# Expert tiles inside the attention batches, a shared ring of score banks, and products on a tile of zeros

## The diff under test

The order of the steps becomes an explicit list of ranks, in which the steps of the tiles (`g_...`) stand among those of the batches. Four plans, made after batches 7, 11, 14 and 15, hand out slots 0-8, 9-16, 17-22 and 23-39; the first three take only full tiles of 128 rows that have arrived. By rank, the stores of 19 tiles stand before the last batch's scatter. Padding is split over three queues. PSUM becomes a ring of three banks for first scores, second scores and tiles, one bank for maxima, one for small products, one for products with zeros, and the two output banks as before. Each score product, tanh and exp of the second attention covers 512 columns (one bank) instead of 1024; the exp of the first attention still covers 1024. After each of 12 first-score products and 16 maximum products comes one matmul of a tile of zeros with 256 columns, whose result nobody reads.

```diff
+WARM = 1
+RINGS = {'s': 3, 'm': 1, 'p': 1}
+RING_OF = dict(a="p", b="s", d_mx="m", d="p", e="s", p="p", g="s")
+PLANS = [(7, 0, 9), (11, 9, 17), (14, 17, 23), (15, 23, SLOTS)]
...
-        scores1 = psum("scores1", [P, 1024])
-        scores2 = psum("scores2", [P, 1024])
-        peaks = psum("peaks", [P, 512])
-        prep = psum("prep", [P, 512])
+        ring = {k: [psum(f"ring_{k}{j}", [P, 512]) for j in range(count)] for k, count in RINGS.items()}
+        warm = psum("warm", [P, 512])
...
+        def bank(name, n):
+            k = ring_of(name)
+            return ring[k][turn[name, n] % RINGS[k]]
...
+            def claim(name, n):
+                k = ring_of(name)
+                before = turn[name, n] - RINGS[k]
+                if before >= 0:
+                    user, at = turns[k][before]
+                    wait(pe, READER[user][0], at, READER[user][1])
+
+            def w(n, j):
+                if n == 0 and j == 0:
+                    pe.wait_ge(s_p.sem, s_p.upto(0, "blank"))
+                for _ in range(WARM):
+                    nc.tensor.matmul(warm[:, 0:256], blank[:, 0:P], blank[:, 0:256], start=True, stop=True)
...
-            def b_tanh(n, u):
-                act.wait_ge(b_t.sem, b_t.upto(n, f"sc{u}"))
+            def b_tanh(n, w):
+                u, j = w // 2, w % 2
+                act.wait_ge(b_t.sem, b_t.upto(n, f"sc{w}"))
                 wait(act, c_t, n - 1, f"pv{u // 3 * 2 + 1}")
-                nc.scalar.activation(p1[:, u], scores1[:], ACT.Tanh, scale=float(ISQ / CAP)).then_inc(b_s.sem, 1)
+                nc.scalar.activation(p1[:, u, j * 512:(j + 1) * 512], bank(f"b_sc{w}", n)[:], ACT.Tanh,
+                                     scale=float(ISQ / CAP)).then_inc(b_s.sem, 1)
...
-                nc.scalar.activation(p2[:, u], scores2[:], ACT.Exp, scale=float(ISQ)).then_inc(e_s.sem, 1)
+                nc.scalar.activation(p2[:, u, j * 512:(j + 1) * 512], bank(f"e_sc{w}", n)[:], ACT.Exp,
+                                     scale=float(ISQ)).then_inc(e_s.sem, 1)
...
+            def g_row(s):
+                k = plan_of(s)
+                sp.wait_ge(r_v.sem, r_v.upto(k, "row"))
+                if s == PLANS[k][1]:
+                    last = PLANS[k][0]
+                    for n in (last - 1, last):
+                        wait_turn(sp, rows_out[n % 2], n, 2, 16 * T)
...
+                nc.vector.tensor_tensor(full[:], over(cnt[:], TOK // P),
+                                        const["steps" if final else "ends"].rearrange("p (e k) -> p e k", e=E),
+                                        ALU.is_gt).then_inc(r_v.sem, 1)
...
+            def q_act(n):
+                act.wait_ge(r_v.sem, r_v.upto(LAST, "pad"))
+                for e in range(3, 6):
+                    at = act.value_load(padpos[0:1, e:e + 1], min_val=0, max_val=E * REGION - P)
+                    act.dma_start(routed[bass.ds(at, P), :], padrow[:, :]).then_inc(pads_out[1], 16)
```

More of the change, by code:

```diff
@@ L59, in constants @@
         steps=rows(np.tile(np.arange(TOK // P) * P, (E, 1))),
+        ends=rows(np.tile(np.arange(TOK // P) * P + P - 1, (E, 1))),
         upto=rows(e[None, :] <= e[:, None]),
@@ L82, in upto, with __init__ @@
         return n * len(self.names) + self.names.index(name) + 1
+class PlanSteps:
+    def __init__(self, sem, names, after, before):
+        self.sem = sem
+        self.names = [names.split() + after.split() for _ in PLANS[:-1]] + [before.split() + names.split()]
+    def upto(self, k, name):
+        return sum(len(names) for names in self.names[:k]) + self.names[k].index(name) + 1
 def wait(eng, steps, n, name):
@@ L157 @@
[L157 to L161, removed]
+WARM = 1
+RINGS = {'s': 3, 'm': 1, 'p': 1}
+RING_OF = dict(a="p", b="s", d_mx="m", d="p", e="s", p="p", g="s")
+PLANS = [(7, 0, 9), (11, 9, 17), (14, 17, 23), (15, 23, SLOTS)]
+LAST = len(PLANS) - 1
+ONLY = dict(p_bT=(0,), p_bTc=(0,), p_plan=tuple(last for last, *_ in PLANS), q_sp=(B - 1,), q_act=(B - 1,), q_pool=(B - 1,))
@@ L164, in batch_order, with ring_of, plan_of @@
+def ring_of(name):
+    return RING_OF.get(name[:4]) or RING_OF[name[0]]
+def plan_of(s):
+    return next(k for k, (_, lo, hi) in enumerate(PLANS) if lo <= s < hi)
 def batch_order():
-    steps = [(BATCH_AT[n] + at[PART[n]], name, n) for name, *at in SEQ for n in range(B)]
+    steps = [(rank, name, n) for name, ranks in ORDER.items()
+             for n, rank in zip(ONLY.get(name, range(len(ranks))), ranks)]
     return [(name, n) for _, name, n in sorted(steps)]
@@ L277, in post_ln_block @@
         pos = sb("pos", [P, 2, T], I32)
+        fr = sb("fr", [P, E + 1])
+        fdiff = sb("fdiff", [P, E])
+        given = sb("given", [P, E + 1])
+        taken = sb("taken", [P, E])
+        took = sb("took", [P, E])
+        leap = sb("leap", [P, E])
+        slotc = sb("slotc", [P, SLOTS])
+        slotf = sb("slotf", [P, SLOTS])
         cnt = sb("cnt", [P, E])
@@ L304, in post_ln_block @@
         t_idx = sb("t_idx", [P, 4], I32)
-        ps_hT = [scores1[:, 512 * j:512 * j + P] for j in range(2)]
-        ps_up = [scores2[:, 512 * j:512 * j + FF] for j in range(2)]
-        ps_down = [out1[:, 0:D], out2[:, 0:D]]
         o = 0
@@ L332, in post_ln_block @@
         a_p = steps("a_p", "rms stack")
-        b_t = steps("b_t", "sc0 sc1 sc2 sc3 sc4 sc5")
-        b_s = steps("b_s", "tanh0 exp0 tanh1 exp1 tanh2 exp2 tanh3 exp3 tanh4 exp4 tanh5 exp5")
+        b_t = steps("b_t", " ".join(f"sc{j}" for j in range(12)))
+        b_s = steps("b_s", " ".join(f"tanh{j}" for j in range(12)))
+        b_x = steps("b_x", "exp0 exp1 exp2 exp3 exp4 exp5")
         b_p = steps("b_p", "mask0 mask1 mask2 mask3 mask4 mask5")
@@ L347, in post_ln_block @@
         d_w = steps("d_w", "qT kT")
-        n_v = steps("n_v", "nm")
         d_p = steps("d_p", "stack")
         m_t = steps("m_t", MAXES)
-        m_v = steps("m_v", MAXES)
-        e_t = steps("e_t", " ".join(f"sc{j}" for j in range(8)))
-        e_s = steps("e_s", " ".join(f"exp{j}" for j in range(8)))
+        m_v = steps("m_v", MAXES + " nm")
+        e_t = steps("e_t", " ".join(f"sc{j}" for j in range(16)))
+        e_s = steps("e_s", " ".join(f"exp{j}" for j in range(16)))
         f_t = steps("f_t", "pv0 pv1 pv2 pv3 ob oT y hT gate rank")
@@ L357, in post_ln_block @@
         f_p = steps("f_p", "rstd sum id")
-        r_v = steps("r_v", "padf pad cnt full ntile below csum jump passed e pjump r row e7 es")
-        pads_out = sem("pads_out")
+        r_v = PlanSteps(sem("r_v"), "dist fdiff full ntile below jump csum leap passed pjump e r e7 first es row", "given taken took fr", "padf pad")
+        pads_out = [sem(f"pads_out{j}") for j in range(3)]
         tile_in = [sem(f"tile_in{j}") for j in range(8)]
@@ L408, in post_ln_block, with bankh @@
         order = batch_order()
-        PREP_READ = dict(a_xT=(a_s, "xT"), a_qkv=(a_v, "in"), a_qT=(a_w, "qT"), a_kT=(a_w, "kT"), d_xT=(d_s, "xT"),
-                         d_qkv0=(d_v, "qkv0"), d_qkv1=(d_v, "qkv1"), d_qT=(d_w, "qT"), d_kT=(d_w, "kT"), d_mT=(n_s, "mT"))
-        turns = [step for step in order if step[0] in PREP_READ]
-        turn_before = dict(zip(turns[1:], turns))
+        READER = dict(a_xT=(a_s, "xT"), a_qkv=(a_v, "in"), a_qT=(a_w, "qT"), a_kT=(a_w, "kT"), d_xT=(d_s, "xT"),
+                      d_qkv0=(d_v, "qkv0"), d_qkv1=(d_v, "qkv1"), d_qT=(d_w, "qT"), d_kT=(d_w, "kT"), d_mT=(n_s, "mT"),
+                      p_bT=(bias_s, "x"), g_hT=(hT_s, "x"), g_up=(relu_s, "x"), g_down=(z_v, "z"))
+        READER.update({f"b_sc{j}": (b_s, f"tanh{j}") for j in range(12)})
+        READER.update({f"e_sc{j}": (e_s, f"exp{j}") for j in range(16)})
+        READER.update({f"d_mx{j}": (m_v, f"max{j}") for j in range(16)})
+        turns = {k: [step for step in order if step[0] in READER and ring_of(step[0]) == k] for k in RINGS}
+        turn = {step: j for k in RINGS for j, step in enumerate(turns[k])}
+        def bank(name, n):
+            k = ring_of(name)
+            return ring[k][turn[name, n] % RINGS[k]]
+        def bankh(name, n):
+            return bank(name, n)[:].bitcast(F16)
         def pipeline(parts):
@@ L421, in numbered @@
                 parts[f"{stem}{j}"] = lambda n, j=j: part(n, j)
[L423 to L427, removed]
         block = ctx.enter_context(nc.Block())
@@ L462, in _ @@
                 sp.dma_start(dst, src).then_inc(weights_in, 16)
-            pipeline(dict(a_load=a_load, d_m=d_m))
-            for j in range(2):
-                sp.wait_ge(rows_out[j], 16 * T * B // 2)
-            sp.wait_ge(pads_out, 16 * E)
-            sp.wait_ge(idle_rows, 16 * IDLE)
-            sp.wait_ge(r_v.sem, r_v.upto(0, "es"))
-            def load_rows(s):
+            def g_row(s):
[5 more added lines that the diff above has]
+                        wait_turn(sp, rows_out[n % 2], n, 2, 16 * T)
+                    if last == B - 1:
+                        sp.wait_ge(pads_out[0], 16 * 3)
```

(211 more changed lines are left out.)

304 lines of the change are left out of this document (164 added, 140 removed), and 173 rows, old and new, of tables (ORDER, SEQ).

## The computation

```python
x = layernorm(x + attn(x))            # 16 heads of 8, 4 key heads, RMS norm, rope
#   scores = tanh(q k / sqrt(8) / 50) * 50, causal, softmax, y @ w_o
hn = layernorm(x) * g1 + b1
x = x + softmax(q k / sqrt(8)) v @ wo + bo   # 16 heads of 8, not causal
hn2 = layernorm(x) * g2 + b2
idx = argmax(hn2 @ gate_w + gate_b)          # one of 8 experts
y = relu(hn2 @ w1[idx] + b1[idx]) @ w2[idx] + b2[idx]
x = layernorm(x + y)
```

## Where the time went without the edit

| what | value |
|---|---|
| median of 3 runs (lowest, highest) | 805.69 us (803.34, 808.22) |
| profiled execution, its span | 804.07 us, 802.3 us |
| granted TensorE clock, mean | 0.798 |
| busy: TensorE, VectorE, ScalarE, GpSimd | 605.2, 493.0, 433.8, 462.3 us |
| last scatter of a batch's rows starts | 663.9 us |
| chain that ended last | PE 49%, issue 17%, DVE 16%, POOL 8%, ACT 5% |

### Profiler output for the unedited kernel

One profiled execution on the slowest core, in us unless ns is written; L12 is line 12 of the kernel. 1 busy time (PEld: TensorE's weight loads), 2 busy tenths in 40 slices (PEclk: granted clock), 3 DMA queues, 4 the chain that ended last, 5 costly groups with the idle time before them and its releaser, 6 DMA issues.

```text
span 802.3 us, 15029 instructions
## 1 busy us (share of the span) xinstructions
PE 605.2 (75%) x5065; PEld 324.1 (40%) x5065; DVE 493.0 (61%) x1397; ACT 433.8 (54%) x650; POOL 462.3 (58%) x492
## 2 busy tenths in 40 slices
PE   1365667989888899988888898878788560688883
PEld 0133323343443444434344353433433230677773
DVE  1235566686778887778788888576655322245443
ACT  1555265674758667576775866654324310455652
POOL 4566655576667586756776576460311115388875
PEclk9986757787798887889879878696566565899997
DMA  6201000000000000000000000000000002555560
GB/s 159 79 1 63 7 1 8 1 9 1 22 8 16 15 9 22 21 1 23 1 22 15 8 15 2 16 15 1 15 0 15 14 14 88 159 175 177 176 184 17
DMA packets 27324, 31.94 MB, mean 40 GB/s; under 512 B 6970, under 2 KB 18912, under 8 KB 27248
## 3 DMA queue, kind: packets, MB, share of 16 engines
q1 hardware_dynamic: 22896, 22.29, 9.6%
q0 software_dynamic: 3200, 7.51, 2.6%
q10 hardware_dynamic: 1152, 1.17, 0.5%
HBM read 22.24 MB, written 9.11 MB: 39 GB/s over the span
## 4 chain that ended last, share of the span: by engine, by line
PE 49%; issue 17%; DVE 16%; POOL 8%; ACT 5%; SPq 2%; DMA 1%; another core or an unknown queue 1%; POOLq 0%; ACTq 0%; DVEq 0%
PE out L675 9%; PE peaks L639 7%; DVE mx L995 6%; PE scores L740 5%; PE out L749 4%; PE scores L661 3%; PE prep L611 3%; POOL rs L1148 3%; PE scores L546 2%; ACT p L770 2%; PE out L559 2%; POOL stack L1151 2%; PE out L572 2%; PE prep L510 2%; PE out L583 2%
## 5 line engine op out<-in xcount | busy, mean ns | idle before, releaser
L995 DVE TENSOR_REDUCE mx<-peaks 128x2 f32<-128x512 f32 x256 | 176.2, 688 | 97.2 <-PE peaks L639 93.4
L801 ACT ACTIVATE p<-scores 128x1024 f32<-128x1024 f32 x128 | 131.0, 1023 | 59.8 <-PE scores L661 59.1
L639 PE MATMUL peaks<-kc,qs 32*128 32x256 f16 x512 | 119.5, 321 | 41.2 <-DVE mx L995 37.2
L1167 POOL TENSOR_SCALAR_AFFINE_SELECT p<-p 128x512 f32<-128x512 f32 (+1 forms) x96 | 78.6, 832 | 88.7 <-ACT p L774 88.6
L770 ACT ACTIVATE p<-scores 128x1024 f32<-128x1024 f32 x96 | 98.0, 1020 | 47.1 <-PE scores L546 46.0
L1148 POOL TENSOR_TENSOR rs<-ms,small 128x40 f32<-128x40 f32 x16 | 108.4, 6773 | 20.7 <-DVE ms L887 20.6
L774 ACT ACTIVATE p<-p 128x1024 f32<-128x1024 f32 x96 | 101.6, 1058 | 1.7
L675 PE MATMUL out<-p,v 128*32 128x256 f32 x1024 | 97.3, 517 | 0.0
L1151 POOL TENSOR_SCALAR stack<-stack 128x256 f16<-128x256 f16 (+1 forms) x96 | 66.2, 710 | 42.6 <-DVE stack L980 40.0
L661 PE MATMUL scores<-qs,kc 32*128 32x256 f16 x512 | 70.2, 342 | 21.0 <-ACT p L801 16.1
L639 PEld LDWEIGHTS peaks<-kc,qs 32*128 32x128 f16 x512 | 30.9, 98 | 116.4 <-DVE mx L995 93.5
(11 more groups left out here) (137 smaller groups left out, 1065.0 us busy)
## 6 DMA issues: line engine op xcount, KB each, us to landing
w_up<-in_L_ffn_w SPq DMA_DIRECT2D x40, 256.0 KB
t_row<-routed_rows SPq DMA_DIRECT2D x40, 132.0 KB, 2.1
xs<-in_L_attn_x SPq DMA_DIRECT2D x16, 128.0 KB, 2.2
routed_rows<-padrow SPq DMA_DIRECT2D x8, 132.0 KB, 1.9
qs<-mT SPq DMA_DIRECT2D x64, 2.0 KB
out<-t_y,t_idx POOLq DMA_INDIRECT x40, 2.6
b_down<-in_L_ffn_b SPq DMA_DIRECT2D x1, 512.0 KB, 5.1
routed_rows<-row,pos POOLq DMA_INDIRECT x32
```

The lines of the kernel that those rows point to most:

```text
L639: mm = nc.tensor.matmul(peaks[:, g * S:(g + 1) * S], qs2[32 * i:32 * i + 32, n % 2, 2 * k + g, t * P:(t + 1) * P], kc2[32 * i:32 * i + 32, ...
L801: nc.scalar.activation(p2[:, u], scores2[:], ACT.Exp, scale=float(ISQ)).then_inc(e_s.sem, 1)
L995: nc.vector.tensor_reduce(mx2[:, t, i, 2 * k:2 * k + 2], peaks[:].rearrange("p (g s) -> p g s", g=2), X, ALU.max).then_inc(m_v.sem, 1)
L1167: nc.gpsimd.affine_select(out=w, in_=w, compare_op=ALU.is_ge, fill=0.0, base=0, pattern=[[0, w.shape[1]], [1, P]], channel_multiplier=-1). ...
```

## On the chip

Run time went up by 1.1%.

The changed kernel takes 817.32 us (median of 13 runs, 809.17 to 828.07) against 805.69 us before: ratio 1.0113, 95% interval 1.0081 to 1.0144. It is slower by about 1%; 705 us was forecast, and the range ended at 755. Some of its executions were disturbed and took longer; the ratio leaves them out (the median of the others is 814.91 us).

A forecast was written before the change was run, and what follows sets the result against it. The prediction took two stages to set the time: batches in which no engine is full, then 40 expert tiles alone. It summed 630 us for the batches and 75 behind the last scatter to 705 us, range 665 to 755.

The forecast's parts named there:

- zero products: In TensorE's gaps in the batches: expected to lift the clock above 0.83; 28 cost at most 9 us per batch.
- the batch stage: All batches up to the last scatter: 630 us instead of 664, from products running ahead and a higher clock.
- products that run ahead: Batch stage: three score banks let products run ahead of ScalarE; no size of its own.
- The tail: Behind the last scatter: 75 us in place of 138, 21 tiles in 55 us and about 20 for the rest.
- Halving the scores: ScalarE in the batches: 512 columns about 650 ns, 0.28 us more per pair, 3.9 us per batch, with 10 us free.
- The way to slower: Batch stage: clock does not rise, zero products (up to 144 us) and tiles (45) add over 75: about 815 us; slower 0.06.

## Looking back

### Why the prediction was wrong

**The main cause: the new fixed order of the batch steps.** Two kernels that differ in that list alone take 799.05 and 852.97 us, 53.9 us apart. That order makes a batch 38.3 us long instead of 33.55. Both have the tiles behind the batches, no zero products, halved scores and a ring of four banks. The longer batches cost 15 x 4.8 = 72 us; the new order starts the batches 14 us earlier (its first maxima are done at 109.6 instead of 123.5 us) and so gets some of it back. The step that failed is the batch stage of the prediction, 630 us: it took the pace of the batches over from the kernel before and added improvements to it; it gave the new list no price at all, though the diff replaced the place of every step on every engine.

**How the order costs.** TensorE does the same products and waits 4.2 us per batch in either order; the same work keeps it busy 34.1 us instead of 29.3, at a mean granted clock of 0.72 instead of 0.84 (1.2 and 2.4 GHz are the two levels behind that mean). Busy time times clock is 24.6 us both times, so by these rows the lower clock accounts for the whole 4.8 us per batch. In the trace of the changed kernel TensorE waits on VectorE from 265 to 275 us (busy 4.25 and 4.08 of 5 us, the longest wait 0.92 us), and then runs 15 us at half clock without a gap:

```profile
265.00:270.00 5.00, 4.25 (x42) 2.51 (x35) 4.62 (x14) 1.65 (x2) 5.00 (x10) 0.86 0.00 0
270.00:275.00 5.00, 4.08 (x44) 2.16 (x44) 3.70 (x10) 0.93 (x2) 0.79 (x1) 0.82 0.02 5
275.00:280.00 5.00, 5.00 (x32) 2.81 (x25) 3.04 (x10) 2.63 (x5) 1.63 (x2) 0.50 0.07 26
280.00:285.00 5.00, 5.00 (x23) 2.66 (x21) 1.58 (x3) 2.67 (x6) 0.43 (x1) 0.50 0.09 30
285.00:290.00 5.00, 5.00 (x42) 1.50 (x43) 3.31 (x9) 2.34 (x5) 1.07 (x1) 0.50 0.02 3
```

PE is the first busy column, DVE the third, ACT the fourth; the clock is the third number from the end. The Trainium skill, "TensorE: Matmul & The Clock Gate", section "HAM oscillation — how this bites in real kernels", says that long waits for DMA in each round of a loop put TensorE back to half clock. The fall after 265 to 275 us has the same order, waits and then half clock, but these waits are short and on VectorE; that they caused the fall is not shown. The Trainium skill, same page, Part 1, "The HAM clock gate", has activity release the throttle. Here TensorE was busy, as the profile counts it, 15.00 of 15 us from 275 to 290 us and the clock stayed at 0.50, so the Trainium skill and the trace differ, and the measurement decides.

That the clock is how the order costs is read from the rows and not shown by a run, since no run set the clock by itself. Which steps of the list matter was not tried, nor was the old order with the tiles streamed among the batches.

**The batch stage, forecast at 630 us, ended with the last scatter at 736.9.** The 73 us above the 663.9 of the kernel before split as follows, each from the last scatter of one kernel to that of the next: with the old order, halved scores, a ring of four banks, tiles behind and no zeros it lies at 660.4 (-3); the new order makes it 716.8 (+56); three banks instead of four, 721.6 (+5); the zero products, 731.6 (+10); 19 tiles among the batches, 736.9 (+5). Each is read from one profiled execution, and executions of one kernel lie about 10 us apart, so the terms of 3 and 5 us are not clear of that spread. The other 34 of the 107 us by which the stage overran its 630 are a gain that the prediction expected from products that run ahead and from a higher clock, without working out its size. With the ring of four banks and the old order, no more than 3 us of it showed.

**The zero products were mis-sized on both sides.** The prediction expected them to sit in TensorE's gaps and lift the clock above the 0.83 that the kernel before has between 300 and 400 us, and gave 144 us as the most that they could cost. They do lift it: the mean over the whole run is 0.768 without them, 0.825 with them and 0.869 with twice as many. Between 300 and 400 us the changed kernel has 0.69 without them and 0.80 with them, so the new order took more of the clock than they gave. The lift pays back nearly all that they cost and no more: leaving them out takes the kernel from 817.32 to 809.07 us, and doubling them adds 21 us. Without them the kernel is level with the one before (ratio 1.0013), so the 1% by which the change lost is about their price, on top of an order (some 54 us lost) and a streaming (some 50 us gained) that nearly cancel.

**The tail was right in length, in part by luck.** The prediction made 138 us behind the last scatter into 75, as 21 tiles of 2.6 us and 20 us of the rest; it measured 77, with 21 stores left. But some of those tiles had most of their products behind them already. Nearly all that were left lie in this stretch (the first number behind the comma is TensorE's busy time, with its count of products):

```profile
750.00:804.00 54.00, 41.93 (x297) 37.76 (x297) 22.70 (x103) 25.64 (x85) 34.50 (x51) 0.91 0.42 118
```

At 17 products a tile, 297 are 17.5 tiles in 54 us, 3.1 us each: fewer tiles than forecast, each slower, and the two misses cancel. The other 23 us are 13 before this stretch and 10 behind it. The prediction also called GpSimd the fullest engine of the old tile loop, at 65.10 of 80 us; TensorE, at 67.43, was fuller. Streaming the tiles is worth 52 us with the zero products (869.06 to 817.32) and 49 without (857.94 to 809.07).

**Halving the scores was priced near enough, and as harmless.** A 512-column activation was estimated at 650 ns and took 605. Put alone into the kernel before, the cut gave 802.53 us, ratio 0.993.

**The way to slower named 815 us, for another reason.** It had the clock stay down while zeros and tiles lengthened the batches by 75 us. That its 815 lies beside the measured 817.32 is luck: of the 73 us the zeros were about 10, the tiles 5 and the order, which it does not name, 56.

### What to carry to other kernels

When a diff replaces the fixed order in which engines issue their steps, the period of the pipeline is a new unknown: price it as a term of its own and widen the range, even if every instruction stays. To look for the harm, cut one period into short slices and see whether the engines' busy times stay level or come in turns; 25 of 60 slices near half clock, with ScalarE busy less than half of the time in them, was the sign here. Test an order by swapping the list alone, with buffers large enough to hold either.

### What the runs showed of the hardware

Products of a zero tile raise the granted clock (0.768, 0.825, 0.869 for none, 448 and 896 of them). They are not free: 448 of them were 109.5 us of busy time in the changed kernel, some of it overlapping that of other products. Leaving them out took 38.3 us from TensorE's busy time (697.7 to 659.4) but only 8 us from the kernel, and the other products took longer (those of the maxima 324 ns instead of 307). And a TensorE with no idle time in the profile can stay at half clock: 15.00 of 15 us from 275 to 290 us at 0.50.
